# Routed experts in a graph layer: first experts and second experts in two passes, sums carried through memory

**Profile.** One profiled execution on the slowest core, in us unless ns is written; L12 is line 12 of the kernel. 1 busy time (PEld: TensorE's weight loads), 2 busy tenths in 40 slices (PEclk: granted clock), 3 DMA queues, 4 the chain that ended last, 5 costly groups with the idle time before them and its releaser, 6 DMA issues.

```text
span 476.9 us, 9405 instructions
## 1 busy us (share of the span) xinstructions
PE 382.1 (80%) x2270; PEld 321.5 (67%) x2270; DVE 378.5 (79%) x1451; ACT 325.9 (68%) x723; POOL 320.1 (67%) x324
## 2 busy tenths in 40 slices
PE   1778889989998972579999999999999999992000
PEld 0556768877887762468888888888888888992000
DVE  4378998889898887189999888888888888882582
ACT  1387778878877851578888888889888887781000
POOL 3165577777777777787777777778777777777000
PEclk9998999999999996589999999999999999998555
DMA  8662245445443993949989777766677656870899
GB/s 231 217 178 68 67 123 134 145 132 147 134 133 110 163 142 100 327 145 304 317 292 299 266 262 245 249 246 247 238 253 257 237 215 237 305 311 26 358 396 301
DMA packets 66437, 102.01 MB, mean 214 GB/s; under 512 B 8685, under 2 KB 46105, under 8 KB 65360
## 3 DMA queue, kind: packets, MB, share of 16 engines
q1 hardware_dynamic: 33392, 37.03, 27.7%
q10 hardware_dynamic: 24352, 47.19, 26.3%
q0 software_dynamic: 8640, 17.19, 11.5%
HBM read 35.00 MB, written 26.40 MB: 129 GB/s over the span
## 4 chain that ended last, share of the span: by engine, by line
POOL 39%; issue 28%; PE 10%; DVE 8%; DMA 6%; ACT 5%; POOLq 1%; ACTq 1%; SPq 1%; DVEq 0%
POOL expert_out L461 25%; POOL routed_rows L445 13%; DMA W2hl<-expert_out 4%; PE bank L533 3%; PE bank L511 3%; DMA X<-in_x_dram 2%; ACT relu_sb L688 2%; PE bank L524 2%; DVE relu_sb L909 1%; ACT pT L704 1%; DVE nmax L916 1%; ACT h_sb L679 1%; PE bank L551 1%; PE bank L501 1%; SPq L380 1%
## 5 line engine op out<-in xcount | busy, mean ns | idle before, releaser
L461 POOL DMA_INDIRECT expert_out<-Wstage,out_row x142 | 165.0, 1162 | 47.4 <-issue 47.4
L445 POOL DMA_INDIRECT routed_rows<-X,slot x128 | 126.4, 988 | 38.9 <-issue 37.4
L767 ACT ACTIVATE Wstage<-bank,bT 128x512 f32<-128x512 f32 (+1 forms) x156 | 96.9, 649 | 2.3 <-PE bank L602 1.6
L1280 DVE TENSOR_TENSOR gTl<-Wstage,gTh 128x1024 fp32r<-128x1024 f32 (+1 forms) x78 | 88.2, 1130 | 2.7
L1278 DVE CAST gTh<-Wstage 128x1024 fp32r<-128x1024 f32 (+1 forms) x78 | 55.2, 708 | 11.9 <-ACT Wstage L767 11.4
L750 ACT ACTIVATE Wstage<-Wstage 128x128 f32<-128x128 f32 x142 | 58.8, 486 | 6.1 <-DMA Wstage<-routed_rows 6.1
L600 PE MATMUL bank<-xTh,W1now 128*128 128x512 f32 (+1 forms) x156 | 62.7, 402 | 0.0
L619 PE MATMUL bank<-gTh,W2now 128*128 128x512 f32 (+1 forms) x156 | 61.4, 393 | 0.0
L602 PE MATMUL bank<-xTh,W1now 128*128 128x512 f32 (+1 forms) x156 | 59.1, 379 | 0.0
L601 PE MATMUL bank<-xTl,W1now 128*128 128x512 f32 (+1 forms) x156 | 59.1, 379 | 0.0
L621 PE MATMUL bank<-gTh,W2now 128*128 128x512 f32 (+1 forms) x156 | 58.2, 373 | 0.0
(11 more groups left out here) (179 smaller groups left out, 807.6 us busy)
## 6 DMA issues: line engine op xcount, KB each, us to landing
W1now<-W1hl ACTq DMA_DIRECT2D x37, 512.0 KB
W2now<-W2hl ACTq DMA_DIRECT2D x37, 512.0 KB, 3.5
Wstage<-routed_rows SPq DMA_DIRECT2D x32, 268.0 KB, 3.0
adj_sb<-in_adj_dram SPq DMA_DIRECT2D x32, 256.0 KB
Wstage<-in_L_ffn_W_dram ACTq DMA_DIRECT2D x16, 256.0 KB, 4.0
W1hl<-expert_out SPq DMA_DIRECT2D x4, 1024.0 KB, 8.1
W2hl<-expert_out SPq DMA_DIRECT2D x4, 1024.0 KB, 16.4
out_dram<-X ACTq DMA_DIRECT2D x8, 512.0 KB, 7.1
```

What stands on the lines that cost most here:

```text
L445: pool.indirect_dma_start(xs, bass.IndirectOffsetOnAxis(ap=slot[:, n, k:k + 1], axis=0), X[:, n, :], None).then_inc(rows_sent[0 if g < GA ...
L461: pool.indirect_dma_start(ytok, bass.IndirectOffsetOnAxis(ap=out_row[:, b, q:q + 1], axis=0), ys[:, i % YRING, q, :], None, bounds_check=S ...
L767: nc.scalar.activation(g_sb[:, c, 0:n], U[c][:, 0:n], ACT.Gelu, bias=bT[:, bass.ds(e * C + c, 1)]).then_inc(s["gelu_done"], 1)
L1280: dve.tensor_tensor(gTl[:, b, c, 0:w], g_sb[:, c, 0:w], gTh[:, b, c, 0:w].bitcast(F32), ALU.subtract).then_inc(s["g_lo"], 1)
```

**Starting point.**

| | before |
|---|---|
| time, median of 3 runs | 477.79 us (476.1 to 478.44) |
| profiled execution, its own time | 478.59 us |
| profiled execution, span | 476.9 us |
| PE busy, share of the span | 382.1 us, 80% |
| DVE busy | 378.5 us, 79% |
| ACT busy | 325.9 us, 68% |
| POOL busy | 320.1 us, 67% |
| GpSimd's scatter of token rows | 128, 988 ns each |
| GpSimd's scatter of tile results | 142, 1162 ns each |

**Reference program.**

```python
# x (32, 256, 128), adj (32, 256, 256); W1 (8, 128, 512), W2 (8, 512, 128)
x = x + gnn(layernorm(x), adj, W, a)          # per graph: masked softmax attention
xf = layernorm(x).reshape(-1, 128)            # 8192 tokens
gate_logits = xf @ Wg + bg
top_w, top_i = top_k(gate_logits, 2)          # two of eight experts
top_w = softmax(top_w, axis=-1)
w_dense = sum(one_hot(top_i, 8) * top_w[..., None], axis=1)
out = 0
for e in range(8):
    h = gelu(xf @ W1[e] + b1[e])
    out = out + w_dense[:, e:e + 1] * (h @ W2[e] + b2[e])
return x + out
```

**Modification.** Each token row now goes to `routed_rows` in two separate phases, one for first experts and one for second ones; counts, positions and tables are kept for both. A first phase of 23 tiles (16 whole, 7 half) and a second of 23 follow each other, 46 in all; 5 tiles instead of 16 belong to those that may start from the first 24 graphs. A tile's results are no longer only multiplied by the gate: DVE adds them to a `ys` block that a transfer has filled ahead of it (the carry). In the first phase the carry is the token's own row out of `routed_rows`, and the sum is scattered to `first_sums`, at the row that the token's second copy has. In the second phase the carry is the block of `first_sums`, and the sum is scattered straight to the output. The read-back, the adds in `X` and the stores at the end are gone. More empty rows are written (15 transfers at first, not 7; then 24, not 8). `RING` (row blocks) goes from 6 to 9, `YRING` (result blocks) from 3 to 5, and a row block is freed by its tile's scatter.

```diff
-RSTD, SHIFT, FIRST_GATE, GAP_EXP, FIRST_EXPERT, NUMBER = range(D, ROW)
+RSTD, SHIFT, GATE1, GATE2, SLOT2, NUMBER = range(D, ROW)
-NA = 16
-NP = TOK * K // W - NA
+NA = 5
+NP = TOK // W
 NS = E - 1
-SLOTS = NA + NP + NS
+PART = NP + NS
+SLOTS = K * PART
-RING = 6
-YRING = 3
+RING = 9
+YRING = 5
+CLAG = 5
 def quarters(i):
-    return Q if i < NA + NP else HALF // P
+    return Q if i % PART < NP else HALF // P
 # sync: empty rows ahead of the tiles
-            for t in range(E - 1):
-                sp.dma_start(xs[E * STRIDE + t * W:...], blank).then_inc(s["pads_done"], 16)
+            for k in range(K):
+                for t in range(E - 1):
+                    first = k * PHASE + E * STRIDE + t * W
+                    sp.dma_start(xs[first:first + W, :]..., blank).then_inc(s["pads_done"], 16)
+            rest = sums[PHASE + E * STRIDE:K * PHASE, :]
+            sp.dma_start(rest..., none.to_broadcast([P, PAD_ROWS // P, D])).then_inc(s["pads_done"], 16)
             def load_tile(i):
                 if i >= RING:
-                    sp.wait_ge(s["xt_ps"], i - RING + 1)
-                    sp.wait_ge(s["row_gates"], i - RING + 1)
+                    sp.wait_ge(tile_out[b], scattered(i - RING))
+            def wait_sums():
+                for b in range(RING):
+                    sp.wait_ge(tile_out[b], scattered(max(range(b, PART, RING))))
+            def load_carry(i):
+                b, n, o = i % YRING, quarters(i), i - YRING
+                if o >= 0:
+                    sp.wait_ge(tile_out[o % RING], scattered(o))
+                if i < PART:
+                    src = xs[bass.ds(rows[i], n * P), 0:D]
+                else:
+                    src = sums[bass.ds(rows[i], n * P), :]
+                sp.dma_start(ys[:, b, 0:n, :], src...).then_inc(carry_in[b], 16)
-            for j in range(SLOTS):
+            for j in range(SLOTS + CLAG):
                 if j == NA:
-                    sp.wait_ge(s["tab_ready"], 5)
-                    sp.wait_ge(s["pads_done"], 16 * (2 * E - 1))
+                    for e in range(E):
+                        close_region(0, e)
+                    sp.wait_ge(s["tab_ready"], 8)
+                    sp.wait_ge(s["pads_done"], 16 * (K * (E - 1) + 1 + E))
                     sp.wait_ge(rows_sent[1], 16 * T * K * (G - GA))
+                if j == PART:
+                    sp.wait_ge(s["pads_done"], 16 * (K * (E - 1) + 1 + 3 * E))
...
-                load_tile(j)
+                if on(j, 0, SLOTS):
+                    load_tile(j)
...
+                if j == PART + CLAG:
+                    wait_sums()
+                if on(j, CLAG, SLOTS):
+                    load_carry(j - CLAG)
             for b in range(RING):
                 sp.wait_ge(tile_out[b], scattered(max(range(b, SLOTS, RING))))
-            for c in range(NCH):
-                sp.dma_start(ybuf[c], y_tiles[:, ...]).then_inc(y_in[c], 16)
 # gpsimd
             def send_tile(i):
+                to, last, col = (sums, XS_ROWS - 1, SLOT2) if i < PART else (out_rows, TOK - 1, NUMBER)
                 for q in range(quarters(i)):
                     pool.indirect_dma_start(
-                        ytok, bass.IndirectOffsetOnAxis(ap=out_row[:, b, q:q + 1], axis=0),
-                        ys[:, i % YRING, q, :], None, bounds_check=SKIP - 1, oob_is_err=False
+                        to, bass.IndirectOffsetOnAxis(ap=xt[:, b, q, col:col + 1].bitcast(I32), axis=0),
+                        ys[:, i % YRING, q, :], None, bounds_check=last, oob_is_err=False
                         ).then_inc(tile_out[b], 16)
 # scalar
-            for c in range(NCH):
-                act.wait_ge(s["second_add"], c + 1)
-                act.dma_start(out_tiles[:, ...], X[:, c * CH:(c + 1) * CH, 0:D]).then_inc(s["stored"], 16)
 # vector
-            def find_rows(i): ...
-            def find_gates(i): ...
             def weigh_y(i):
                 ready(dve, "y_ps", i)
-                dve.tensor_tensor(ys[:, i % YRING, 0:n, :], bank[7][:, 0:n * P]..., row_gate..., ALU.mult
-                                  ).then_inc(s["y_scaled"], 1)
+                dve.wait_ge(carry_in[i % YRING], i // YRING * 16 + 16)
+                for q in range(n):
+                    y = ys[:, i % YRING, q, :]
+                    m = dve.scalar_tensor_tensor(out=y, in0=bank[7][:, q * P:(q + 1) * P], scalar=xt[:, b, q, gate:gate + 1],
+                                                 in1=y, op0=ALU.mult, op1=ALU.add)
+                m.then_inc(s["y_scaled"], 1)
-            for j in range(SLOTS + 3):
-                if j < 11:
-                    second_table(j)
+            for n in range(5):
+                second_table(n)
+            for j in range(SLOTS + 3):
...
-            for c in range(NCH):
-                dve.wait_ge(y_in[c], 16)
-                dve.tensor_tensor(xc, xc, yc[:, :, 0, :], ALU.add).then_inc(s["first_add"], 1)
-                dve.wait_ge(s["first_add"], c + 1)
-                dve.tensor_tensor(xc, xc, yc[:, :, 1, :], ALU.add).then_inc(s["second_add"], 1)
```

More of the change, by code:

```diff
@@ L39 @@
 E1 = E + 1
+KE = K * E
 PAD_ROWS = (E - 1) * W
 STRIDE = TOK + W
-XS_ROWS = E * STRIDE + PAD_ROWS
-SKIP = TOK * K
-assert NA <= GA * N * K // W - (E - 1)
+PHASE = E * STRIDE + PAD_ROWS
+XS_ROWS = K * PHASE
+SKIP = XS_ROWS
+assert NA <= GA * N // W - (E - 1)
 HIDE = -2.0 ** 56
@@ L70, in build @@
     xs = nc.dram_tensor("routed_rows", (XS_ROWS, ROW), F32, kind="Internal").ap()
-    ytok = nc.dram_tensor("expert_out", (K * TOK, D), F32, kind="Internal").ap()
+    sums = nc.dram_tensor("first_sums", (XS_ROWS, D), F32, kind="Internal").ap()
     x_tiles = x.rearrange("g (t p) d -> p (g t) d", p=P)
-    out_tiles = out.rearrange("g (t p) d -> p (g t) d", p=P)
+    out_rows = out.rearrange("g n d -> (g n) d")
     adj_tiles = adj.rearrange("g (t p) j -> g p t j", p=P)
     W2_chunks = W2.rearrange("e (c p) d -> p (e c) d", p=P)
-    y_tiles = ytok.rearrange("(p n k) d -> p (n k d)", k=K, p=P)
     with ExitStack() as ctx:
@@ L90, in build @@
         w2_in = [ctx.enter_context(nc.semaphore(f"w2_in{i}")) for i in range(2)]
-        y_in = [ctx.enter_context(nc.semaphore(f"y_in{i}")) for i in range(NCH)]
+        carry_in = [ctx.enter_context(nc.semaphore(f"carry_in{i}")) for i in range(YRING)]
         bank = [ctx.enter_context(nc.psum_tensor(f"bank{i}", [P, 512], F32)) for i in range(8)]
@@ L165, in build @@
-        picked = sb("picked", [P, 2, NS])
+        counted = sb("counted", [P, K, E])
+        whole = sb("whole", [P, K, E1])
+        begun_any = sb("begun_any", [P, K, E])
+        odd = sb("odd", [P, K, E])
+        all_odd = sb("all_odd", [P, K])
+        left = sb("left", [P, K, E])
+        starts = sb("starts", [P, K, E1])
+        offset = sb("offset", [P, K, E1 + 1])
+        jump = sb("jump", [P, K, E1])
+        begun = sb("begun", [P, K, E1])
+        begun_odd = sb("begun_odd", [P, K, E1])
@@ L166, in build @@
+        done_to = sb("done_to", [P, E1])
+        done9 = sb("done9", [P, K, E1])
+        shifted = sb("shifted", [P, K, E1])
+        passed = sb("passed", [P, K, NJ])
+        pair = sb("pair", [P, 2, K, NJ])
+        spill = sb("spill", [P, K])
+        single_no = sb("single_no", [P, K, NS])
+        is_single = sb("is_single", [P, K, NS])
+        single = sb("single", [P, 2, K, NS])
+        spilled = sb("spilled", [P, 2, K, NS + 1])
+        picked = sb("picked", [P, 2, K, NS])
         eid_i = sb("eid_i", [1, SLOTS + 8], I32)
@@ L222, in build @@
         pT = tmp("pT", [P, 2, T, N])
+        cut = tmp("cut", [P, K, E, CUTS])
+        summed = tmp("summed", [P, K, E1, E])
+        past = tmp("past", [P, K, NJ, E1])
+        jumps = tmp("jumps", [P, K, NJ, E1])
         early.close()
@@ L257, in read_experts @@
         def read_experts(eng, experts, i):
-            if i % 8 == 0 and i < SLOTS:
-                n = min(8, SLOTS - i)
+            if i == 0 or (i >= NA and (i - NA) % 8 == 0 and i < SLOTS):
+                n = NA if i == 0 else min(8, SLOTS - i)
                 _, values = nc.values_load_multi_w_load_instructions(
@@ L346, in _ @@
             sp.wait_ge(rows_sent[0], 16 * T * K * GA)
+            rows = {}
             def load_tile(i):
@@ L1004, in place @@
                 if step == 2:
                     ready2(dve, "posmask_ready", g)
-                    ready2(dve, "gates_ready", g)
-                    ready2(dve, "expert_noted", g)
+                    with nc.allow_low_precision(reason="a sum of one row number and zeros, all whole"):
+                        dve.tensor_reduce(slot[:, g * T:g * T + T2, :], posm[:].rearrange("p t (k e) -> p t k e", k=K),
+                                          AX.X, ALU.add).then_inc(s["slots_found"], 2)
@@ L1008, in place @@
+                if step == 3:
+                    ready2(dve, "slots_found", g)
+                    ready2(dve, "gates2_ready", g)
                     ready2(dve, "shift2", g)
```

(76 more changed lines are left out.)

294 lines of the change are left out of this document (121 added, 173 removed).

**Forecast.** PE was taken to bound the tile stage. Terms: 23 (half tiles) + 14 (stall) + 1.5 (clock) + 3 (seam) - 35.7 (end) = about +6, plus 2 for crowded transfers: +8, so 486 us, range 479 to 494.

**Effect.** New time over old: 1.0404, so slower.

| | before | after |
|---|---|---|
| time, median | 476.95 us (475.49 to 478.44) | 497.13 us (494.54 to 497.58) |
| ratio to before | | 1.0404 (95% interval 1.0371 to 1.0437) |
| profiled execution, span | 476.9 us | 495.3 us |
| PE busy | 382.1 us | 410.4 us |
| DVE busy | 378.5 us | 380.2 us |

The forecast was 486 us, at most 494. The direction was right and the size was not.

The account below looks back on a forecast made before the run.

Parts of the forecast that it names:

- the removed end: End of the kernel: read-back, adds and stores removed, worth 35.7 us, all of it on the path.
- PE bounds the tile stage, at 6.4 us for a whole tile: Tile stage: PE busy 40 of 40 us, DVE 34.9, POOL 31.3; a whole tile takes 6.4 us.
- Seven more half tiles, 3.2 us each, 23 us, and 2 more for crowded transfers: Tile stage: seven added half tiles on PE cost 23 us; transfers crowding the 14 half tiles some 2 us.
- a reckoned weighing: Tail of the kernel before: whole tile 31 falls at 416, last scatter through at 438.8, leaving 3.2 us per half tile.
- The first weighing waits for its carry until 235 us: Near the start: carry of tile 0 loads after the wait for all rows; weighed at about 235, not 217.8.
- The extra empty rows: Ahead of the first tiles: 3.7 MB, about 10 us, delay them, but inside the stall for the carry.
- The price of the start, 14 us and 1.5 for the clock: Start of the tile stage: 14 us lost as PE runs only 3 us ahead, plus 1 or 2 for a falling clock.
- The seam costs 3 us: Between the phases: two scatters, landing and first carry take about 9 us where a tile takes 6.4; 3 us.
- its +8: Whole kernel: about +6 us from the summed terms and some 2 us for crowded transfers.
- The strongest way to the other side: Start: stall mostly hidden by delays already paid; at 5 us, with half tiles at 3 us, 473 us.

**Why the prediction had the direction and not the size.**

The main cause of the slower time is the seven extra half tiles. The change splits each expert's rows in two phases, so each phase has its own seven tiles of 256 rows. With those of the first phase left out (and with them their results and the first sums), the kernel took 468.51 us: 28.6 us less than the changed kernel's 497.13, and 0.980 (0.978 to 0.982) of the kernel before. They alone turn a gain of 2% into a loss of 4%. The second cost is the start of the tile stage, 15.3 us, and both stand against a gain of about 31 us at the end.

The forecast failed by sizes, in three steps. It put the removed end at 35.7 us, and 30 to 31 were won. It put the seven half tiles at 25 us, and leaving them out gave 28.6. And it put ScalarE's reads of the expert table at nothing, and they cost about 2 us.

Point by point:

- *PE bounds the tile stage, at 6.4 us for a whole tile.* It held for whole tiles. From 380 to 420 us of the changed kernel PE was busy 40.0 of 40 us, with 35.1 for DVE. The four narrow multiply-adds (343 ns each, 1.37 us, for one of 0.68 us and three small operations of about 0.2) cost nothing there.
- *The end is worth 35.7 us.* This is the term with the largest error. From the last weighing to the end of the span it took 43.1 us before and takes 12.1 after, so 31.0 were won. The forecast let the kernel end when its last scatters land, 2.4 us after the last one is issued, as in the kernel before. In the changed kernel the last one is issued by 489.0 and the span ends at 495.3, 6.3 us later. After 490 us its profile shows no transfer and no engine at work; what the kernel waits for in these 5 us is open.
- *Seven more half tiles, 3.2 us each, 23 us, and 2 more for crowded transfers.* It was too low: 28.6 us were measured. The 3.2 was taken from the tail of the kernel before, by dividing the time from a reckoned weighing (416 us, in truth 412.8) to the last scatter. The tail's own steps are shorter still, 3.0 us on average and 1.8 and 1.9 for the last two, since nothing follows and the pipeline runs empty. In the changed kernel, half tiles among half tiles in the second phase are 3.3 to 3.7 us apart, and the seven of the first phase took 33.2 us. Part of these 33.2 is work on the whole tiles behind them, so the fair price is read over a stretch with whole tiles at both ends: six whole tiles took 38.3 us before, and six whole tiles with the seven half ones and the seam among them took 69.4. Of the 31.1 us more, PE was busy for 25.5, which is 3.6 us for a half tile, and stood for 5.6, of which 5.2 were waits for ScalarE. The transfers explain little of it: with an eighth of the weights loaded for half tiles, the DMA share fell from 0.91 and 0.84 to 0.44 in the first 20 us of this part, and the seven still took 31.5 us. Why a half tile keeps PE busy for more than half of a whole one's 6.4 us, and whether another order of ScalarE's work would remove the waits, was not tested.
- *The first weighing waits for its carry until 235 us.* It came at 235.3, and this mechanism held. In four runs that leave the start as it is, the first block landed at 198.6 to 201.8 us and the first weighing still came at 232.9 to 236.3, after a wait of 7.8 to 10.9 us for the carry. The extra empty rows, which push the first block from 191.9 to 205.2 us, lie inside this wait as forecast: with those of the second phase written later it landed at 193.1 and the first weighing came at 235.9. The price of the start, 14 us and 1.5 for the clock, fits too (tile 4 is weighed 15.3 us later than before), but the share of the clock is partly luck. In the profiled execution of the changed kernel the granted clock was 1.00 from 225 us on, as its late first block left PE little time to stand; with the table reads aligned PE waited 6.2 us and the clock was 0.50 from 235 to 240 us. One limit was left out: tile 5 can't be loaded before all rows are scattered, at 230 us. The kernel before had 16 tiles to work on ahead of the last rows; a phase of half the rows has 5. So with the carries loaded early the kernel took 492.3 us, only 4.9 less. With the empty rows of the second phase written later it took 500.7, for PE then waited 12.3 us in one piece and its granted clock was 0.79 from 220 to 235 us and 0.63 from 235 to 245. With both it took 497.1, and PE waited 8.7 us for tile 5.
- *The seam costs 3 us.* It was smaller. With the wait and the sums' reading left out the kernel took 495.8 us, 1.4 less, with overlapping runs, and the stretch of 69.4 us around the seam took 69.3. Half tiles ahead of it cover it: with them left out, six whole tiles and the seam took 5.1 us more than six whole tiles in the kernel before.
- *Left out of the forecast: ScalarE's reads of the expert table.* With 5 and not 16 tiles ahead of the wait for all rows, the reads of eight entries begin at 5, 13, 21 and so on, and each runs across a multiple of eight. These five took 3.1 to 4.5 us, where the reads of the kernel before took 589 ns in the median, and the engine stood still for 12.0 us behind them. With the reads moved back to multiples of eight the median was 746 ns, and the kernel took 494.2 us, 2.9 less, or 1.6 less when each is measured against the kernel before beside it. The Trainium skill, in DMA: Bandwidth & Descriptors, section Latency and other measured facts, gives a floor of some 600 ns for such a load. The trace agrees for the aligned reads of the kernel before (547 to 749 ns, but once 1.8 us), and shows five to seven times as much for the five others.

The two profiled spans differ by 18.4 us, and divided at the weighings of the same tiles this is 15.3 to tile 4, 1.8 over the next nine whole tiles, where a slow read falls, 31.1 around the half tiles and the seam, 0.4 over the later whole tiles, and -30.2 from the last whole tile to the end. The forecast had 15.5, nothing, 28, nothing and -35.7. So it was short by 5.5 us at the end of the kernel, by 3.1 at the half tiles and the seam, and by 2.2 at the stretches of whole tiles with their reads, and 0.2 too high at the start, which leads from its +8 to +18.4. The medians differ by 20 us; the last 2 are within the spread of single runs.

The strongest way to the other side was a start that costs only 5 us because its delays hide one another. They did hide one another, but what was left cost 15.3 us.

**What to carry to other kernels.**

When a change splits routed work into passes, count the remainder tiles first: they come once per pass, and their price must be read where whole tiles follow them, not in a tail that runs empty. A pass with half the rows also has far fewer tiles that can start early, so look at what covers the wait for the last rows. When an index into a table shifts, look at the length of the register reads in the trace. And when another transfer becomes the last work of a kernel, don't take it that the span closes as soon behind it: here 5 us without any work stood there, where it had been 1.

**What the runs showed of the hardware.**

ScalarE's read of eight 32-bit entries of a table into registers took 547 to 749 ns in the kernel before, where it begins at a multiple of eight (a fifth read, of seven entries, took 1.8 us), and 3.1 to 4.5 us in the changed kernel, where it begins at 5, 13, 21, 29 and 37 and so runs across a multiple of eight. Reads that begin elsewhere and stay within eight were short: 746 ns for the three entries from 5, 625 ns for entry 45 alone. In the run with aligned reads, at a DMA share of 0.95, the longest was 1064 ns.

Crowded transfers seem to stretch a read that is already long. Among the half tiles with light weights one took 2.0 us, where the DMA share was 0.44. In the run with late spare rows and early carries one took 7.0 us at a DMA share of 1.03:

```profile
L257 ACTq TENSOR_LOAD <-eid_i x1: 6957/6957/6957, 281.1 to 281.1; - x1
```

Whether the border is 32 bytes of the table's own address or another wasn't tried.
